# An attention block with a routed expert layer on one core: denser third batch, rounding by ScalarE and two sum banks in the last stretch

## The diff under test

In the third batch two sorted pairs go into a cycle, from cycle 230: 52 of 60 fall before cycle 256, and the dense pairs follow from 260 (before: 277) to 323. The first two batches start their pairs one cycle later. The gate's steps on VectorE leave two steps between the second and third of them, slots are scattered three to a cycle, w1 is fetched from four pairs ahead (before three), behind the splits of that cycle, and the last half's stages sit closer together. For pairs from cycle 256 on ScalarE writes `mid_hi` itself by a second Relu from the bank, so VectorE only subtracts; and blocks whose sums begin after cycle 256 take two PSUM banks in turn.

```diff
-SORT = dict(count=17, rank=19, slots=20, scatter=24, up=37)
+SORT = dict(count=18, rank=20, slots=21, scatter=25, up=38)
 for b in range(SORTED):
-    UP_AT += [batch_start(b) + SORT["up"] + 4 * i // 5 for i in range(SBLOCKS * CH)]
+    pairs, cycles = (5, 4) if b < SORTED - 1 else (2, 1)
+    UP_AT += [batch_start(b) + SORT["up"] + cycles * i // pairs for i in range(SBLOCKS * CH)]
+FIRST_LATE = sum(c < CYCLES for c in UP_AT)
 def w1_cycle(n):
-    return UP_AT[CH * n - 3]
+    return UP_AT[CH * n - 4]
-R = dict(... trow=12, rturn=16, b2=17)
+R = dict(... trow=12, rturn=17, b2=18)
-R_LAST = dict(load=1, invert=11, den=12, proj=14, moments=15, norm=17, turn=19, win=21, logits=22, gate=23, rturn=28, b2=29)
+R_LAST = dict(load=1, invert=7, den=8, proj=9, moments=10, norm=12, turn=14, win=16, logits=17, gate=18, rturn=24, b2=25)
+        def d_bank(n):
+            return O_BANK if n % 2 and DOWN_AT[CH * n] > CYCLES else D_BANK
+        def last_in_bank(n):
+            return max((m for m in range(max(0, n - 2), n) if d_bank(m) == d_bank(n)), default=-1)
-                if 0 <= 2 * i < COLS:
-                    return b, range(2 * i, 2 * i + 2)
+                if 0 <= 3 * i < COLS:
+                    return b, range(3 * i, min(3 * i + 3, COLS))
# TensorE, down(f)
                     weights_ready(n, 2)
-                    need(pe, "e_moved", min(n, NS))
-                    need(pe, "weighed", n - NS)
+                    m = last_in_bank(n)
+                    if d_bank(n) == O_BANK:
+                        pe.wait_ge(sig("o_moved"), UNITS)
+                    if m >= 0 and is_sorted(m):
+                        pe.wait_ge(sig("e_moved"), m + 1)
+                    if m >= NS:
+                        pe.wait_ge(sig("weighed"), m - NS + 1)
# ScalarE, up
+                        if split_by_vector(f):
+                            act.wait_ge(sig("down_done"), f - MIDS + 1)
+                            act.wait_ge(sig("b_filled"), B_AT[piece] + 1)
+                            act_fn(mid_hi[:, f % MIDS, cols], b_bank(piece)[:, cols], ACT.Relu, bias=...).then_inc(sig("mid_rounded"), 1)
                         drain(piece, mid[:, f % 2, cols], ACT.Relu, cols=cols, bias=...)
# VectorE, split_mid(f)
                 dve.wait_ge(sig("b_drained"), B_AT["up", f] + 1)
+                dve.wait_ge(sig("mid_rounded"), f - FIRST_LATE + 1)
                 need(dve, "mid_split", f)
-                dve.wait_ge(sig("down_done"), f - MIDS + 1)
-                ch.link(nc.vector.tensor_copy(mid_hi[:, s, cols], mid[:, f % 2, cols]))
                 tt(mid_lo[...], mid[...], mid_hi[...].bitcast(F32), ALU.subtract).then_inc(sig("mid_split"), 1)
# GpSimd, each cycle
-                    if c == w1_cycle(n):
-                        fetch_w(n, 0)
                     if c == w2_cycle(n):
                         fetch_w(n, 1)
                 for f in UPS_IN[c]:
                     split_mid(f)
+                for n in range(NS):
+                    if c == w1_cycle(n):
+                        fetch_w(n, 0)
```

More of the change, by code:

```diff
@@ L122, in dense_end @@
     return DOWN_AT[CH * (NS + (h - FIRST_DENSE + 1) * E) - 1]
-R = dict(load=1, invert=3, den=4, proj=5, moments=6, norm=7, turn=9, win=10, logits=11, gate=12, trow=12, rturn=16, b2=17)
-R_LAST = dict(load=1, invert=11, den=12, proj=14, moments=15, norm=17, turn=19, win=21, logits=22, gate=23, rturn=28, b2=29)
+R = dict(load=1, invert=3, den=4, proj=5, moments=6, norm=7, turn=9, win=10, logits=11, gate=12, trow=12, rturn=17, b2=18)
+R_LAST = dict(load=1, invert=7, den=8, proj=9, moments=10, norm=12, turn=14, win=16, logits=17, gate=18, rturn=24, b2=25)
 def stage(h):
@@ L704, in down @@
                     weights_ready(n, 2)
-                    need(pe, "e_moved", min(n, NS))
-                    need(pe, "weighed", n - NS)
+                    m = last_in_bank(n)
[5 more added lines that the diff above has]
+                        pe.wait_ge(sig("weighed"), m - NS + 1)
                 pe.wait_ge(sig("mid_split"), f + 1)
                 at, cols = C * i, slice(0, width(n))
-                in_parts(bank(D_BANK)[:, cols], w2[:, n % 2, at:at + C], w2[:, n % 2, DM + at:DM + at + C], mid_hi[:, f % MIDS, cols], mid_lo[:, f % MIDS, cols],
+                in_parts(bank(d_bank(n))[:, cols], w2[:, n % 2, at:at + C], w2[:, n % 2, DM + at:DM + at + C], mid_hi[:, f % MIDS, cols], mid_lo[:, f % MIDS, cols],
                          i == 0, i == CH - 1).then_inc(sig("down_done"), 1)
@@ L1017, in _ @@
                         need(act, "mid_split", f - 1)
+                        if split_by_vector(f):
+                            act.wait_ge(sig("down_done"), f - MIDS + 1)
+                            act.wait_ge(sig("b_filled"), B_AT[piece] + 1)
+                            act_fn(mid_hi[:, f % MIDS, cols], b_bank(piece)[:, cols], ACT.Relu, bias=w1[:, n % 2, at:at + 1].bitcast(F32)).then_inc(sig("mid_rounded"), 1)
                         drain(piece, mid[:, f % 2, cols], ACT.Relu, cols=cols, bias=w1[:, n % 2, at:at + 1].bitcast(F32))
@@ L1024, in _ @@
                                 act.wait_ge(sig("b_filled"), B_AT["rows", n - 2] + 1)
-                            act_fn(eT[:, n % 2, :], bank(D_BANK)[:, 0:SLOT], ACT.Identity, bias=w2[:, n % 2, 2 * DM + CH:2 * DM + CH + 1].bitcast(F32)).then_inc(sig("e_moved"), 1)
+                            act_fn(eT[:, n % 2, :], bank(d_bank(n))[:, 0:SLOT], ACT.Identity, bias=w2[:, n % 2, 2 * DM + CH:2 * DM + CH + 1].bitcast(F32)).then_inc(sig("e_moved"), 1)
                     elif piece[0] == "xturn":
@@ L1181, in second_steps @@
                     ch.did(red(gm[:, :], g1[:, :, :], X, ALU.max))
-                if at == 2:
+                if at == 4:
                     ch.wait()
@@ L1190, in second_steps @@
                     ch.did(stt(g0[:, :, :], first, -2.0, pr[:, :, :], ALU.mult, ALU.add))
-                if at == 3:
+                if at == 5:
                     ch.wait()
@@ L1194, in second_steps @@
                     ch.did(tt(g2[:, :, :], g0[:, :, :], over_experts(gm), ALU.is_ge))
-                if at == 4:
+                if at == 6:
                     ch.wait()
@@ L1198, in second_steps @@
                     ch.did(red(gm[:, :], g2[:, :, :], X, ALU.max))
-                if at == 5:
+                if at == 7:
                     ch.wait()
@@ L1202, in second_steps @@
                     ch.did(tt(g1[:, :, :], first, other, ALU.add))
-                if at == 6:
+                if at == 8:
                     ch.wait()
@@ L1206, in second_steps @@
                     ch.did(red(gm[:, :], pr[:, :, :], X, ALU.add))
-                if at == 7:
+                if at == 9:
                     ch.wait()
@@ L1210, in second_steps @@
                     tt(route[:, :, :], pr[:, :, :], over_experts(gm), ALU.mult).then_inc(sig("routed"), 1)
-                if at in (8, 9) and h < FIRST_DENSE:
-                    k = at - 8
+                if at in (10, 11) and h < FIRST_DENSE:
+                    k = at - 10
                     dve.wait_ge(sig("routed"), h + 1)
@@ L1284, in weigh @@
                 dve.wait_ge(sig("down_done"), CH * (NS + n + 1))
-                tt(weighted[:, n % 2, :], bank(D_BANK), route_bc[:, n % 2, :], ALU.mult).then_inc(sig("weighed"), 1)
+                tt(weighted[:, n % 2, :], bank(d_bank(NS + n)), route_bc[:, n % 2, :], ALU.mult).then_inc(sig("weighed"), 1)
             def split_mid(f):
+                s, cols = f % MIDS, slice(0, width(f // CH))
                 dve.wait_ge(sig("b_drained"), B_AT["up", f] + 1)
+                dve.wait_ge(sig("mid_rounded"), f - FIRST_LATE + 1)
                 need(dve, "mid_split", f)
-                dve.wait_ge(sig("down_done"), f - MIDS + 1)
-                s, cols = f % MIDS, slice(0, width(f // CH))
-                ch.link(nc.vector.tensor_copy(mid_hi[:, s, cols], mid[:, f % 2, cols]))
                 tt(mid_lo[:, s, cols], mid[:, f % 2, cols], mid_hi[:, s, cols].bitcast(F32), ALU.subtract).then_inc(sig("mid_split"), 1)
```

## The computation

```
h  = layernorm(x) * (1 + ca) + sa
x  = x + ga * attention(h)            # 16 heads of width 8, 1024 keys
t  = (layernorm(x) * (1 + cb) + sb) @ W_in + b_in
route = top-2 of softmax(t @ W_gate + b_gate) over 8 experts, renormalised
mid  = relu(t @ W1[e] + b1[e])        # 128 -> 512, each expert
eout = mid @ W2[e] + b2[e]            # 512 -> 128
x  = x + gb * ((sum over e of route[e] * eout[e]) @ W_out + b_out)
```

## Where the time went without the edit

| what | before |
|---|---|
| median of the timed runs | 1209.6 us |
| the profiled execution's own time; its span | 1212.89 us; 1211.1 us |
| busy share PE, DVE, ACT, POOL | 84%, 73%, 65%, 49% |
| mean granted TensorE clock | 0.927 |
| 980 to 1020 us: busy PE, DVE, ACT, POOL of 40 us; clock | 36.8, 0.2, 33.5, 27.8; 1.00 |
| 1040 to 1060 us: the same of 20 us; clock | 16.4, 9.4, 7.1, 8.2; 0.76 |
| 1060 to 1080 us: the same of 20 us; clock | 15.8, 9.9, 8.0, 5.7; 0.67 |
| 1120 to 1140 us: the same of 20 us; clock | 16.4, 19.3, 7.9, 7.5; 1.00 |
| 1120 to 1140 us: DMA share, rate | 0.75, 233 GB/s |
| last `pv` product on the chain; last copy of attention's sums (`oT`) | 1023.04 us; 1024.17 us |
| dense `mid` in 1020 to 1100, and in 1100 to 1180 | 8, 46 (of 64) |
| `pv` starts on the chain near the end of attention | 999.33, 1002.78, 1006.23 us |

### Profiler output for the unedited kernel

How to read it: one execution, slowest core, us unless ns; L and a number is a source line. 1 busy time by engine, 2 the same in 40 slices (tenths; PEclk the granted TensorE clock), 3 DMA queues, 4 the chain that set the end, 5 groups by cost and what they waited for, 6 DMA issues and landing times.

```text
span 1211.1 us, 20451 instructions
## 1 busy us (share of the span) xinstructions
PE 1022.3 (84%) x6658; PEld 521.1 (43%) x6658; DVE 883.4 (73%) x1763; ACT 782.2 (65%) x1555; POOL 590.5 (49%) x966
## 2 busy tenths in 40 slices
PE   4658899899988889889897988898879899688795
PEld 3223334333322344445432444454424445676674
DVE  6856788889899777667787877677878720458985
ACT  2057777678767677777776778777767787343342
POOL 3714474300004465665546766665567667335311
PEclk9569999999999898999898999999989999778998
DMA  3415567611111434453334435343325334545762
GB/s 119 146 40 191 180 210 232 198 38 58 39 38 57 120 106 129 122 165 118 103 95 117 120 120 170 122 137 123 93 76 140 116 109 140 185 147 178 227 208 80
DMA packets 102337, 154.77 MB, mean 128 GB/s; under 512 B 16524, under 2 KB 65480, under 8 KB 102232
## 3 DMA queue, kind: packets, MB, share of 16 engines
q1 hardware_dynamic: 86200, 99.61, 27.3%
q0 software_dynamic: 16032, 53.86, 14.2%
HBM read 108.36 MB, written 44.54 MB: 126 GB/s over the span
## 4 chain that ended last, share of the span: by engine, by line
PE 50%; DVE 23%; ACT 9%; issue 7%; DMA 6%; POOL 3%; SPq 1%; DVEq 0%; POOLq 0%; ACTq 0%
PE ps L674 16%; PE ps L659 15%; DVE mxp L1060 12%; ACT probs L919 5%; DVE mid_lo L1294 4%; PE ps L638 4%; DMA w<-w_dram,wrow 3%; PE ps L639 2%; PE ps L640 2%; DVE mid_hi L1293 2%; PE ps L902 2%; PE ps L723 2%; PE ps L664 1%; ACT mid L919 1%; DMA xs<-xs_dram 1%
## 5 line engine op out<-in xcount | busy, mean ns | idle before, releaser
L1060 DVE TENSOR_REDUCE mxp<-ps 128x1 f32<-128x512 f32 x1024 | 655.5, 684 | 176.2 <-PE ps L659 170.0
L919 ACT ACTIVATE probs<-ps 128x512 f32<-128x512 f32 x1024 | 556.1, 596 | 203.9 <-PE ps L664 200.3
L659 PE MATMUL ps<-K,Q 24*128 24x512 f32 x1024 | 271.9, 522 | 108.0 <-DVE mxp L1060 43.8
L674 PE MATMUL ps<-probs,V 128*32 128x512 f32 x2048 | 286.1, 632 | 0.3 <-ACT probs L919 0.3
L659 PEld LDWEIGHTS ps<-K,Q 24*128 24x128 f32 x1024 | 106.0, 192 | 406.0 <-DVE mxp L1060 340.8
L664 PE MATMUL ps<-Q,K 32*128 32x512 f32 x1024 | 266.2, 513 | 2.3 <-ACT mid L919 1.6
L919 ACT ACTIVATE mid<-ps,w 128x256 f32<-128x256 f32 (+1 forms) x244 | 128.6, 533 | 81.4 <-DVE mid_lo L1294 42.1
L1426 POOL TENSOR_TENSOR mid_lo<-mid,mid_hi 128x256 fp32r<-128x256 f32 x154 | 112.4, 730 | 12.4
L1425 POOL CAST mid_hi<-mid 128x256 fp32r<-128x256 f32 x154 | 61.5, 399 | 113.1 <-ACT mid L919 113.0
L664 PEld LDWEIGHTS ps<-Q,K 32*128 32x128 f32 x1024 | 99.3, 187 | 14.6 <-ACT probs L919 11.0
L1293 DVE CAST mid_hi<-mid 128x512 fp32r<-128x512 f32 (+1 forms) x90 | 40.8, 453 | 84.7 <-ACT mid L919 81.6
(11 more groups left out here) (246 smaller groups left out, 1322.4 us busy)
## 6 DMA issues: line engine op xcount, KB each, us to landing
w<-w_dram SPq DMA_DIRECT2D x32, 516.0 KB, 4.1
K<-k_dram SPq DMA_DIRECT2D x128, 96.0 KB
w_dram<-w SPq DMA_DIRECT2D x16, 512.0 KB, 4.0
o_dram<-oT SPq DMA_DIRECT2D x32, 256.0 KB, 2.2
Q<-q_dram SPq DMA_DIRECT2D x128, 48.0 KB
xs<-xs_dram SPq DMA_DIRECT2D x45, 128.0 KB, 3.0
es_dram<-erow SPq DMA_DIRECT2D x45, 128.0 KB
w_raw<-in_L_ffn_W SPq DMA_DIRECT2D x16, 256.0 KB, 4.2
```

Of the source, the lines that this page charges most:

```text
L659: mm(a_bank(("max", c, k, i)), Q[wm % BUFS][s, P * nt:P * (nt + 1)], K[wm % BUFS][s, HALF * mh:HALF * (mh + 1)], start=True, stop=True).th ...
L674: m = mm(ps[STRIP * j:STRIP * (j + 1), O_BANK, :], V[:, w // (2 * NG), at:at + STRIP], probs[:, c % 2, j, :], start=(mt == 0), stop=(mt == ...
L919: return act_fn(dst, b_bank(key)[part, cols] if src is None else src(b_bank(key)), func, **kw).then_inc(sig("b_drained"), 1)
L1060: red(mxp[:, wm % 2, i // 2, i % 2, 2 * k + j:2 * k + j + 1], a_bank(("max", c, k, j)), X, ALU.max).then_inc(sig("a_drained"), 1)
```

## Forecast, written ahead of the run

It took VectorE (busy 19.3 of 20 us) and TensorE's 1.2 us waits for the one sum bank to bound the dense stretch; 1210 - 20 - 28 + 20 = 1182 us, less some 5, gave 1177 us, range 1156 to 1203.

## Timing with the edit

The kernel now needs 4.1% less time.

The changed kernel takes 1164.85 us (median of four runs, 1160.61 to 1169.68) against 1214.19 us for the kernel before on the same chips: a ratio of 0.9588, 95% interval 0.9499 to 0.9677. The profiled execution took 1167.51 us, its span is 1165.8 us (before: 1211.1), the mean granted clock 0.953 (before: 0.927).

A forecast was written before the change was run, and what follows sets the result against it.

The forecast's parts named there:

- TensorE loses less to the low clock, 5 us: At 1040 to 1080 us: TensorE, kept busier, should lose less to the low clock, worth some 5 us.
- a block falls from 7.0 to 5.75 us, 16 blocks save 20 us: Dense stretch: rounding off VectorE and a second sum bank shorten each four-pair block from 7.0 to 5.75 us, saving 20 us.
- the passage from attention to the dense pairs takes 22 us and 6 more, and saves 28: After attention: 8 sorted pairs left instead of 26; about 56 us become 22, plus 6 for closer last-half stages; saves 28 us.
- the moved pairs cost 20 us in attention: Attention's last 26 cycles: 18 moved pairs cost 14 us through GpSimd's work and about 6 us where w2 arrives late.
- the strongest counter-case: Sorted blocks in attention wait for GpSimd's two splits before the w2 fetch: 3 us for each of 13 blocks, 1216 us.

## Looking back

### Why the prediction was right in its time and wrong in its terms

The forecast was 1177 us (1156 to 1203), the time 1164.85. The range held by luck: a gain of 34.3 us that was not in the sum stood against 20 us in the dense stretch that did not come and a loss in attention 13.5 us larger than forecast, and another saving was 14.4 us larger. Without the 34.3 the time would have been some 1199 us, an estimate from the trace: still in the range, but no longer faster by over 2%.

**The main cause of the measured gain was not in the sum.** Of the 45.3 us between the two profiled executions, 34.3 were gained before cycle 232, in attention stretches that the forecast took as unchanged. Two small moves of the change did most of it. The gate's third step on VectorE waited for an exponential that ScalarE reaches only at the end of its cycle: 16.9 us in seven waits, six of them ahead of cycle 232, and none after the change, which does that step one cycle later. With the steps put back alone the kernel took 8.9 us more, and five of the units that hold them 9.6 us more together. And the first slot load of a sorted batch was issued in the cycle of the last scatter, so TensorE stood for it at the start of each batch, 2.5, 5.0 and 5.0 us. With the sorting steps, the scatter and the pairs' start put back together the kernel took 15.4 us more, and the three units in which the slot loads begin 21.1 us more together. The third batch's wait in the chain of the kernel before (start us, us, what):

```profile
900.00 2.23 DMA xs_dram<-trow,slots
902.23 0.02 issue
902.25 2.14 DMA xs<-xs_dram
904.39 0.04 issue
904.43 0.69 PE ps L716 x2
```

About 10 us of the 34.3 remain, and no run took the other moves there (the order of the w1 fetches, the stages one cycle later) apart. They need no cause of their own: seven kernels of this document with the same code up to cycle 224 reached it at 865.1 to 875.9 us, so one trace against another is uncertain by about as much.

**The term "TensorE loses less to the low clock, 5 us" was looked for in the wrong place.** The forecast put it at 1040 to 1080 us. Ahead of cycle 232 TensorE's busy sum fell from 793.0 to 770.9 us for the same number of matmuls, as the granted clock there rose from 0.93 to 0.96. Much of this belongs to the waits: with the sorting steps, scatter and pairs' start put back, the three units with the slot loads ran at a clock of 0.95, 0.90 and 0.86 and not 1.00, and 9.0 of their 21.1 us more were TensorE's busy sum. So the waits cost more than their own length there. Where pairs were moved in (units 29 to 31) the clock fell instead, from 0.97 to 0.92.

**Step "a block falls from 7.0 to 5.75 us, 16 blocks save 20 us": mis-sized, and given back.** The late block became 5.56, as thought, but 7.0 held only while rows were combined; the late blocks started from about 6.4. And the dense stretch as a whole stayed at 111.8 us: with the third batch's pairs at the old rate and all else changed it is 102.1 us, as the last half's stages then run beside sorted pairs and not in it. The mechanism was right: with VectorE rounding again the kernel took 11.8 us more, with one sum bank 9.7 us more, of which the trace shows 3.7 in the dense stretch. They are not separate gains. Late blocks take 6.4 us with VectorE rounding, be it with one bank or two; only once ScalarE rounds does the second bank take them from 6.0 to 5.6.

**Step "the passage from attention to the dense pairs takes 22 us and 6 more, and saves 28": too long.** The passage took 16.3 us instead of 58.7, 42.4 saved. The stalls of the last half, put here at 6 us, showed in the dense stretch instead.

**Step "the moved pairs cost 20 us in attention": the failed step.** The three units of attention with the moved pairs (cycles 232 to 255) grew by 33.5 us, from 93.0 to 126.5. The sum was GpSimd's own 3.8 us a cycle, against a late cycle of 3.45 us, and 6 us for a late w2. Its working does not hold: 3.8 less 3.45 is 0.35 and not 0.55 us, so 9 us and not 14 over 26 cycles, and 3.45 is about the pace of the last unit alone, while the 24 cycles before the change took 3.87 us each. Against that pace GpSimd's 3.8 us a cycle would have cost nothing.

What the sum lacked is that the engines wait for each other, and that TensorE has the moved pairs' work too. At two pairs a cycle GpSimd's slot split, placed four cycles ahead, needs an `up` product of the next cycle (the last pair of two blocks before is five pairs back: four cycles at the old rate, three at the new). So GpSimd waited for TensorE, 12.4 us in nine waits, then TensorE for the fetch that GpSimd issues after its splits, 8.7 us in seven. The slot split one cycle later alone, or the fetch one cycle earlier alone, gave 124.0 and 123.7 us for the three units, which is no less than kernels with the same code there gave (123.3 to 126.5). Both together gave 115.6, and the kernel then took 1154.87 us. That w2 comes late was named as the strongest counter-case, but not the loop. Of the other 22.6 us of growth no run shows the cause. TensorE's busy sum in these units was 84.6 us before and 100.8 with both moves, for 127 matmuls more, and GpSimd's 65.1 and 98.9; both are then busy for over 85% of the time, and no run took the work of either away.

The landing of such a fetch takes 4.1 us here by the median, while GpSimd is busy 0.97 us with its issue. The Trainium skill, "DMA: Bandwidth & Descriptors", section "Anatomy of one DMA — SWDGE (gpsimd) path", gives a fit of 2.0 us plus the bytes over 436e3; for 528 KB that is an estimate of 3.2 us, so the trace is 0.9 us above it.

**The net of the moved pairs, the change's first item, is nil.** With the old rate of pairs and all else new the kernel took 1159.35 us (ratio 0.9555, interval 0.9461 to 0.9649), against 1164.85 with them moved (0.9499 to 0.9677). The 37.6 us saved after attention came back as 31.7 us in attention and 9.7 us in the dense stretch. The forecast had this at 28 saved and 20 paid, a gain of 8.

### What to carry to other kernels

When one step of a static schedule is made denser, recount every distance that is written in cycles against those written in work items: a wait that fell on an earlier cycle can fall on a later one, and two engines then run in turns. If taking away the wait that the chain names changes nothing, look for the second edge of the loop and remove both. When work is moved into a stretch, add it up for every engine there, and take the pace of the whole stretch, not of its last cycles. And read a diff's smallest shifts against the list of waits over the whole span, not only at its headline place: here 14.5 us of short waits of VectorE cost 8.9 us, and 12.8 us of TensorE's waits for slot loads, with what else was put back beside them, 15.4. Before a gain of a few us in one stretch is believed, see how much that stretch varies between runs whose code is the same there: here by 3 us in 126 and by 11 us in 870.

### What the runs showed of the hardware

In the dense stretch before the change the same VectorE cast takes 1.51 us beside a GpSimd addition and 0.42 us otherwise (timeline, kernel before):

```profile
1121.02 1.32 POOL L1434 TENSOR_TENSOR accT<-accT,weighted 128x512 f32<-128x512 f32 x1 [0.59 <-DVE weighted L1285]
1121.12 1.51 DVE L1293 CAST mid_hi<-mid 128x512 fp32r<-128x512 f32 x1
...
1123.54 0.42 DVE L1293 CAST mid_hi<-mid 128x512 fp32r<-128x512 f32 x1
```

Some 1.1 us of VectorE's time in such a block was thus not its own work but the two engines at once. After the change a subtraction beside the addition takes 1.00 us and not 0.69, and the addition 1.67 us by its mean where it was 1.37, but VectorE has slack (73.2 of the 111.8 us busy, before 99.0). The Trainium skill, "GPSIMD Engine Reference", section "1. Specifications", says that GpSimd shares its SBUF interfaces with VectorE and that some VectorE instructions contend with it; the trace agrees that they slow each other, and no run here tells which port or mode it is.
